# Attention of a tile rebuilt: all its scores at once over four row groups, the mask as a minimum, and one step of order for each engine

### Which function is being tuned?

```python
x = x + _L0_xattn_ref(_layernorm(x), ctx, ctx, ...)          # no mask
x = x + _L0_ffn_ref(_layernorm(x), ...)                      # 32 experts, 8 chosen of 4 groups, plus a shared expert
x = x + _L1_xattn_ref(_layernorm(x), ctx, ctx, mask, ...)
x = x + _L1_ffn_ref(_layernorm(x), ...)                      # layer norm, 8 experts, 2 chosen, residual
# attention, per sequence
scores = jnp.einsum('bhqd,bhkd->bhqk', query, key_h) * scale
scores = jnp.where(mask == 0, jnp.float32(-1000000000.0), scores)   # layer 1
attn = jax.nn.softmax(scores, axis=-1)
x = jnp.einsum('bhqk,bhkd->bhqd', attn, value)
x = x.transpose(0, 2, 1, 3).reshape(q.shape[0], -1, H * DK)
return x @ wo.T + bo
# router of layer 0, per token
scores = jax.nn.sigmoid(h @ gate_w.T); sc = scores + gate_bias
# ... best four groups of eight, best eight experts in them, weights normalised
shared = silu(h @ sh_gate.T) * (h @ sh_up.T) @ sh_down.T
```

### Which lines change?

The scores of a tile are now eight matmuls in a row, over the four groups of 32 rows and into four banks, the groups changing fastest, with one semaphore at the end. The probabilities of a group are turned into the bank that held its scores. Turning and values of tile i now stand in step i (the last group of values in step i+1), and the next scores wait until all four groups are copied back. Pairs of turned tiles (normed rows and h; attention and the shared expert's activations) are put side by side in one bank and copied by one instruction. The router's logits and the ranks share a bank with the values and output projection, and are read by one addition. Output projection, routing and places are each one step earlier in layer 0. In layer 1 the mask is a ceiling: 3e38 where it is set and -1e9 elsewhere, and the minimum with it is taken from the scores. The sums of the expert outputs for the next tiles move to the end of the step. The table of the experts holds weight addresses already multiplied.

```diff
--- before.py
+++ after.py
...
+        xhT = sb("xhT", [P, 2, KC, P])
+        xnT, hT = xhT[:, 0, :, :], xhT[:, 1, :, :]
+        asT = sb("asT", [P, 2, KC, P])
+        attnT, sactT = asT[:, 0, :, :], asT[:, 1, :, :]
...
         ps = [ctx.enter_context(nc.psum_tensor(f"ps{i}", [P, 512], F32)) for i in range(8)]
-        SC, PT, RB, AV, TP, QK, VO = ps[0:2], ps[2], ps[3], ps[4], ps[5], ps[6], ps[7]
+        SC, AV, TP, QK, VO = ps[0:4], ps[4], ps[5], ps[6], ps[7]
+        RB = VO[:, D:D + 2 * E0].rearrange("p (n e) -> p n e", n=2)
...
-                        src = SC[g % 2][:, n * P:(n + 1) * P] if l == 0 else probs[:, hd, :]
+                        src = SC[g][:, n * P:(n + 1) * P] if l == 0 else probs[:, hd, :]
...
-                    copy(probsT[:, g % 2, :, :].rearrange("p h t -> p (h t)"), PT[:]).then_inc(sem(f"pT_c{l}"), 1)
...
+                    copy(probsT[:, g % 2, :, :].rearrange("p h t -> p (h t)"), SC[g][:]).then_inc(sem(f"pT_c{l}"), 1)
+                def both(dst, first, second):
+                    a, b = (0 if first else D), (2 * D if second else D)
+                    return copy(dst[:].rearrange("p n c t -> p (n c t)")[:, a:b], TP[:, a:b])
...
+                    h_on = on[-2 - l]
+                    if on[1] or h_on:
+                        act.wait_ge(sem(f"eT_mm{l}"), i + 2)
+                        if h_on and on[-3 - l]:
+                            act.wait_ge(sem(f"rt_mm{l}"), i - 2 - l)
+                        both(xhT, on[1], h_on).then_inc(sem(f"eT_c{l}"), 1)
+                    if h_on:
+                        t = i - 2 - l
+                        j = odd if l == 0 else 1 - odd
+                        wait(act, f"scat{l}", (t - 1) * (16 * TOPN[l]))
+                        x = copy(hrows[j][:, 0:D], h[:])
+                        if l == 1:
+                            x = copy(hrows[j][:, D:D + 1], con[:, bass.ds(t + C_TOK, 1)])
+                        x.then_inc(sem(f"hs{l}"), 1)
+                    if on[0]:
+                        exps(i, 0)
+                        act.wait_ge(sem(f"v_mm{l}"), i + 1)
+                        copy(vv[:, :, 0:DK], VO[:, 0:D].rearrange("p (h d) -> p h d", d=DK)).then_inc(sem(f"v_c{l}"), 1)
+                        exps(i, 1)
+                        probs_back(i, 0)
+                    if on[-1] or (l == 0 and on[-3]):
+                        act.wait_ge(sem(f"mT_mm{l}"), i)
+                        if on[-2]:
+                            act.wait_ge(sem(f"o_mm{l}"), i - 1)
+                        if l == 0 and on[-4]:
+                            act.wait_ge(sem("sd_mm"), i - 3)
+                        both(asT, on[-1], l == 0 and on[-3]).then_inc(sem(f"mT_c{l}"), 1)
+                    if on[0]:
+                        exps(i, 2)
+                        probs_back(i, 1)
+                    if on[1]:
+                        q, k = qTs[l][1 - odd], kTs[l][1 - odd]
+                        act.wait_ge(sem(f"qk_mm{l}"), i + 2)
+                        for m in range(KC):
+                            for n, c in enumerate((C_EVEN, C_ODD)):
+                                act.activation(k[:, m, n, :], QK[:, m * P:(m + 1) * P], ACT.Identity,
+                                               bias=bkm[:, l, m, n:n + 1], scale=con[:, c:c + 1])
+                        for m in range(KC):
+                            x = act.activation(q[:, m, :], QK[:, D + m * P:D + (m + 1) * P], ACT.Identity,
+                                               bias=bq4[:, l, m:m + 1], scale=DK ** -0.5)
+                        x.then_inc(sem(f"qk_c{l}"), 1)
+                    if on[0]:
+                        exps(i, 3)
+                        probs_back(i, 2)
+                    if h_on:
+                        if l == 0:
+                            act.wait_ge(sem("ranked0"), i - 1)
+                            act.activation(rex[:], posm[:, 1, :], ACT.Exp, scale=-1.0).then_inc(sem("rexp0"), 1)
+                            act.wait_ge(sem("sg_mm"), i - 1)
+                            act.activation(tanh[:], QK[:, 0:D], ACT.Tanh, scale=0.5).then_inc(sem("tanh"), 1)
+                        else:
+                            act.wait_ge(sem("rmax"), i - 2)
+                            act.activation(rex[:, 0:E1], posm[:, 1, 0:E1], ACT.Exp, scale=1.0 / TEMP, bias=wsum[:, 2:3]).then_inc(sem("rexp1"), 1)
+                    if on[0]:
+                        probs_back(i, 3)
...
+            def places_read(l, t, rank, logit):
+                en = EN[l]
+                a, b = (0 if rank else 1), (2 if logit else 1)
+                dve.wait_ge(sem(f"rt_mm{l}"), t + 1)
+                plus = con[:, C_RANK + 2 * E0 * l:C_RANK + 2 * E0 * (l + 1)].rearrange("p (n e) -> p n e", n=2)
+                done(add(posm[:, a:b, 0:en], RB[:, a:b, 0:en], plus[:, a:b, 0:en]), f"ranked{l}")
...
                 def maxima(i, g):
-                    dve.wait_ge(sem(f"sc_mm{l}"), i * NG + g + 1)
-                    src = SC[g % 2][:].rearrange("p (h k) -> p h k", k=P)
+                    src = SC[g][:].rearrange("p (h k) -> p h k", k=P)
                     if l == 1:
                         pg = probs[:, g * HG:(g + 1) * HG, :]
-                        dve.wait_ge(sem("low"), i * NG + g + 1)
-                        dve.memset(waited[:], 0.0)
-                        done(dve.copy_predicated(pg, msk[:].unsqueeze(1).to_broadcast([P, HG, P]), src), "kept")
+                        link(dve.tensor_tensor(pg, src, ceil[:].unsqueeze(1).to_broadcast([P, HG, P]), ALU.min))
                         src = pg
                     dve.tensor_reduce(negmax[:, g * HG:(g + 1) * HG], src, AX.X, ALU.max, negate=True).then_inc(sem(f"max{l}"), 1)
...
                 def body(i, half, odd, on):
-                    if on[-2]:
-
...
-                        wait(dve, f"aT_mm{l}", i - 2)
+                    t = i - 1
+                    if on[0]:
+                        dve.wait_ge(sem(f"sc_mm{l}"), i + 1)
+                        for g in range(NG):
+                            maxima(i, g)
+                    if on[-1]:
+                        dve.wait_ge(sem(f"av_mm{l}"), i * NG)
+                        if on[-2]:
+                            dve.wait_ge(sem(f"mT_mm{l}"), i - 1)
                         av = AV[:, 0:H * VW].rearrange("p (h d) -> p h d", d=VW)
                         link(dve.reciprocal(rden[:].unsqueeze(2), av[:, :, DK:VW]))
                         mul(attn[:], av[:, :, 0:DK], rden[:].unsqueeze(2).to_broadcast([P, H, DK])).then_inc(sem(f"attn{l}"), 1)
...
+                    if on[2]:
+                        if l == 0:
+                            dve.wait_ge(sem("x0_in" if isinstance(i, int) and i + 2 < X0 else "x_in"), 16)
+                        variance(l, 0, xr(i + 2))
+                    if on[-2] and l == 1:
+                        if on[-3]:
+                            dve.wait_ge(sem("hs1"), i - 2)
+                        norm(1, 2, i - 2, h1[:], h[:]).then_inc(sem("hn"), 1)
+                    if on[-2 - l] or on[-3 - l]:
+                        places_read(l, i - 2 - l, on[-3 - l], on[-2 - l])
+                        if l == 1 and on[-3]:
+                            route1_max()
+                    if on[-3 - l]:
+                        places(l, i - 3 - l, 1 - odd if l == 0 else odd)
+                    if on[-1]:
+                        dve.wait_ge(sem(f"biased{l}"), i)
+                        dve.wait_ge(sem(f"o_mm{l}"), i)
                         done(add(xr(t), xr(t), VO[:, 0:D]), f"res{l}")
                         variance(l, 1, xr(t))
...
+                    if on[2]:
+                        if on[1]:
+                            dve.wait_ge(sem(f"eT_mm{l}"), i + 2)
+                        norm(l, 0, i + 2, xr(i + 2), xn[:]).then_inc(sem(f"xn{l}"), 1)
+                    if on[-2 - l]:
+                        (route0, route1)[l](i - 2 - l, odd if l == 0 else 1 - odd)
+                    if on[-1]:
+                        if l == 0:
+                            if on[-2]:
+                                dve.wait_ge(sem("hs0"), i - 1)
+                            norm(0, 1, t, xr(t), h[:]).then_inc(sem("h0"), 1)
+                        else:
+                            done(norm(1, 1, t, xr(t), h1[:]), "h1")
+                            variance(1, 2, h1[:])
+                    if on[-2] and l == 0:
+                        dve.wait_ge(sem("tanh"), i - 1)
                         if on[-3]:
...
+                            dve.wait_ge(sem("mT_mm0"), i)
                         link(dve.scalar_tensor_tensor(sact[:], tanh[:], 1.0, QK[:, 0:D], ALU.add, ALU.mult))
                         dve.scalar_tensor_tensor(sact[:], sact[:], 0.5, QK[:, D:2 * D], ALU.mult, ALU.mult).then_inc(sem("sact"), 1)
-
+                    if on[-3] and l == 0:
+                        dve.wait_ge(sem("sd_mm"), i - 2)
+                        add(xr(i - 3), xr(i - 3), VO[:, 0:D]).then_inc(sem("shared"), 1)
```

(166 more changed lines are left out.)

258 lines of the change are left out of this document (39 added, 219 removed).

### What does the profiler show before the change?

How to read it: one execution, slowest core, us unless ns; L and a number is a source line. 1 busy time by engine, 2 the same in 40 slices (tenths; PEclk the granted TensorE clock), 3 DMA queues, 4 the chain that set the end, 5 groups by cost and what they waited for, 6 DMA issues and landing times.

```text
span 1353.2 us, 26479 instructions
## 1 busy us (share of the span) xinstructions
PE 1204.6 (89%) x6792; PEld 1000.8 (74%) x6793; DVE 632.0 (47%) x2381; ACT 517.1 (38%) x1400; POOL 486.9 (36%) x657
## 2 busy tenths in 40 slices
PE   4999999998359999999679999999996499999995
PEld 3777787875247777777568888888875399999995
DVE  1256766766525666666424555566655111111111
ACT  1655555652022222222136565566662122222221
POOL 1005555546515555555401223333224122222221
PEclk9888999997679999999868888788875599999998
DMA  6323333332455555554523233232220466666666
GB/s 220 100 70 123 127 127 133 131 121 98 168 171 157 153 160 154 156 157 150 186 90 110 78 107 128 79 124 94 75 64 32 134 178 181 181 184 181 181 184 188
DMA packets 98207, 183.93 MB, mean 136 GB/s; under 512 B 15696, under 2 KB 61648, under 8 KB 95696
## 3 DMA queue, kind: packets, MB, share of 16 engines
q1 hardware_dynamic: 75504, 131.23, 31.9%
q0 software_dynamic: 19776, 48.98, 11.4%
q10 hardware_dynamic: 2880, 3.17, 0.7%
HBM read 124.59 MB, written 60.83 MB: 137 GB/s over the span
## 4 chain that ended last, share of the span: by engine, by line
PE 61%; issue 21%; POOL 9%; DMA 2%; SPq 2%; DVE 1%; ACT 1%; POOLq 1%; DVEq 0%; ACTq 0%
PE ps L945 21%; PE ps L988 10%; PE ps L976 9%; PE ps L1065 6%; PE ps L939 6%; PE ps L996 4%; POOL acc L481 4%; PE ps L1127 4%; POOL slots L471 2%; POOL lists L423 2%; DMA lists<-hrows,gpos 1%; SPq L260 1%; DMA arena<-in_wsd 0%; POOL rstd L410 0%; DMA arena<-slots 0%
## 5 line engine op out<-in xcount | busy, mean ns | idle before, releaser
L423 POOL DMA_INDIRECT lists<-hrows,gpos x160 | 157.8, 986 | 73.2 <-issue 73.2
L945 PE MATMUL ps<-arena 128*128 (+1 forms) x588 | 143.2, 387 | 12.7 <-DMA arena<-in_wsd 12.7
L976 PEld LDWEIGHTS ps<-vv,probsT 128*128 128x128 f32 x1024 | 137.3, 208 | 23.1 <-issue 18.5
L471 POOL DMA_INDIRECT slots<-probsT,ids x144 | 140.4, 975 | 33.5 <-issue 29.5
L945 PEld LDWEIGHTS ps<-attnT,arena 128*128 128x128 f32 x1184 | 145.8, 194 | 6.7 <-ACT attnT L493 1.8
L945 PE MATMUL ps<-attnT,arena 128*128 128x128 f32 x1184 | 146.5, 278 | 2.4 <-DMA arena<-in_w 2.4
L410 POOL TENSOR_TENSOR rstd<-vare,con 128x1 f32<-128x1 f32 x80 | 46.5, 582 | 281.4 <-DVE vare L653 280.9
L976 PE MATMUL ps<-vv,probsT 128*128 128x17 f32 x1024 | 140.4, 273 | 0.1
L1153 PE MATMUL ps<-arena,probsT 128*128 x576 | 136.2, 379 | 0.0
L945 PEld LDWEIGHTS ps<-arena 128*128 128x128 f32 x588 | 107.2, 192 | 25.0 <-issue 12.4
L1153 PEld LDWEIGHTS ps<-arena,probsT 128*128 128x128 f32 x576 | 103.9, 190 | 11.1
(11 more groups left out here) (208 smaller groups left out, 2090.2 us busy)
## 6 DMA issues: line engine op xcount, KB each, us to landing
arena<-in_w SPq DMA_DIRECT2D x152, 256.0 KB, 2.9
arena<-lists SPq DMA_DIRECT2D x152, 160.0 KB, 2.5
arena<-slots SPq DMA_DIRECT2D x16, 1024.0 KB, 6.0
arena<-in_we SPq DMA_DIRECT2D x16, 768.0 KB, 4.3
arena<-in_w SPq DMA_DIRECT2D x16, 512.0 KB, 4.1
arena<-lists SPq DMA_DIRECT2D x39, 134.0 KB, 2.1
ctxk<-in_ctx SPq DMA_DIRECT2D x32, 128.0 KB, 2.3
ctxv<-in_ctx SPq DMA_DIRECT2D x32, 128.0 KB, 2.1
```

What stands on the lines that cost most here:

```text
L423: pool.indirect_dma_start(out=lists[l], out_offset=bass.IndirectOffsetOnAxis(ap=gpos[:, k:k + 1], axis=0), in_=hrows[odd][:, 0:ROWS[l]], i ...
L471: pool.indirect_dma_start(out=slots, out_offset=bass.IndirectOffsetOnAxis(ap=ids0[:, 2 * j + k:2 * j + k + 1], axis=0), in_=yo0[j][:, k * ...
L945: mm = pe.matmul(dst, lhs(c), rhs(c), start=c == 0, stop=c == KC - 1)
L976: mm = pe.matmul(AV[:, hd * VW:(hd + 1) * VW], probsT[:, g % 2, n, :], vv[:, hd, :], start=True, stop=True)
```

### What were the times without the change?

| what | number |
| --- | --- |
| median of three runs | 1370.8 us (1360.88 to 1377.74) |
| the profiled execution | 1354.83 us, its span 1353.2 us |
| mean granted clock of TensorE | 0.893 |
| TensorE matmuls, weight loads, VectorE, ScalarE, GpSimd busy | 89%, 74%, 47%, 38%, 36% |
| layer 0, exponentials of a group of four heads | 1.14 us (ScalarE) |
| layer 0, places of a tile, from its first to its last operation | 207.43 to 210.30 us (VectorE) |
| layer 0, one product 128x128 by 128x256 over two chunks | 1.11 us (TensorE) |
| layer 1, masked copy of a group, beside its maximum | 0.73 us, 0.69 us (VectorE) |
| layer 1, 750 to 950 us: turns of the normed rows, two for each tile | 20, so 20.0 us for a tile |

### What did the forecast say?

TensorE was taken to bound attention before, VectorE's chain layer 0 after, with TensorE near the bound in layer 1. The sum was 1371 + 45 - 10 - 17 - 5 = 1384 us, range 1325 to 1430.

### Faster or slower?

Change in run time: +5.2%.

The changed kernel takes 1422.3 us (median of four, 1416.26 to 1428.04) against 1365.84 beside it (median of four, 1356.26 to 1377.74). The ratio is 1.0517, 95% interval 1.0435 to 1.06: slower by 5.2%. Every ratio here compares fast executions only, so it isn't the quotient of the medians (1422.3 / 1365.84 = 1.041; the ratio puts the kernel before at 1422.3 / 1.0517, about 1352 us), and of the changed kernel with h early the trace is of a slow execution (1470.99 us, where its two fast ones took 1444.88 and 1458.72).

A forecast was written before the change was run, and what follows sets the result against it.

The forecast's parts named there:

- That TensorE bounds both layers before, and VectorE's chain layer 0 after: Attention: TensorE busy 260 of 260 us in both stretches before; after, VectorE's chain bounds layer 0, TensorE nearly bounds layer 1.
- That a tile of layer 0 would take 21.3 us, +45 us in all: Layer 0 attention: 13 + 5 + 0.4 + 0.5 + 2.4 = 21.3 us a tile against 17.7, put at +45 us over 16 tiles.
- Scores of a tile at 2.4 us, as only neighbouring row groups overlap: TensorE, both layers: a tile's scores fall from 4.4 to about 2.4 us, with only neighbouring row groups overlapping.
- One step fewer in the drain, -10 us: Attention's drain, counted with layer 0: one step fewer saves about 10 us.
- Layer 1 at 19 instead of 20 us a tile, -17 us: Layer 1 attention: routing is short and TensorE stays near the bound, about 19 us a tile instead of 20, -17 us.
- Multiplied addresses, -5 us in the experts: Experts: weight addresses already multiplied in the table save perhaps 5 us.
- The way to the other side: Attention: four row groups side by side, scores 1.1 us, tiles 17.7 (layer 0) and 18 (layer 1), about 1320 us; no separate chance.

### Why was the prediction half right: the way and the kind of loss, not the size?

The main cause of the measured outcome is that in layer 0 the changed order closes a tile's whole chain inside one step: scores, exponentials, the router's logits, places, residual, routing, h, and then the turn of h, which TensorE makes ahead of the next scores. A tile took 18.0 us before and takes 24.8 now, and attention of layer 0 ends 83 us later (443.0 instead of 359.7). Three parts make the 24.8. The chain at TensorE's full clock takes 20.9 us, read from the one tile of the kernel with the copy of h late whose scores ran at it. TensorE's wait of 3.8 us for h is followed by work at half the clock, at the head of the next chain, and that adds 3.1. ScalarE's copy of h, which stands ahead of the exponentials and waits for eight indirect stores, adds 0.8. With the copy moved behind the exponentials and h normed ahead of the routing, the tile takes 21.3 us, and the ratio to the kernel before falls from 1.0517 to 1.0171. The copy alone brings only 1% (1.041), and h alone makes it worse (1.0738), since its power then delays the stores. With the shared expert's activation also ahead of the routing the tile takes 20.3 us, and the ratio is 1.0139. The routing, 5 us between the residual and the next maxima, is then the longest piece left; that is read from the trace, and no run moved it.

- **That TensorE bounds both layers before, and VectorE's chain layer 0 after**: right as to kind. TensorE's busy share in layer 0 went from all of the time to 77%, and no engine is full. The links of the chain were well priced too. With the copy of h late, one tile had its scores at the full clock: its logits came 8.1 us behind the end of the scores (about 8 in the forecast), and the next scores began 20.9 us behind its own (21.3).
- **That a tile of layer 0 would take 21.3 us, +45 us in all**: this is the step that failed. A tile took 24.8, the distance from the first to the last of the 16 tiles grew by 88.7 us (274.2 to 362.9), and layer 0's attention lost 83. The sum put two things at nothing. The larger is the clock. It priced TensorE's part at the full clock, but TensorE's waits of 3 to 4 us for h are followed by work at 1.2 GHz (the scores 2.09 us instead of 1.15, values 1.89 instead of 1.06), and this work leads to the router's logits, which VectorE waits for. With the copy of h late, a tile whose scores ran at the full clock reached its logits after 9.25 us and took 20.9, and the tiles whose scores ran at half reached them after 12.3 us and more and took 24.0: 3.1 us. In the Trainium skill, "TensorE: Matmul & The Clock Gate", Part 1, TensorE falls to 1.2 GHz after idling and returns after sustained work; the rows behind the wait of 3.83 us agree. The smaller is the loop through GpSimd and the stores: 26.2 us from one copy of h to the next in one tile, of which 12.3 go from the places to the end of the last store and 1.6 to its landing. The copy's waits on stores went from 8.3 to 96.6 us over the whole execution, but most of that was covered by TensorE's slow work: with the copy late a tile still took 24.0 us, so the loop adds 0.8. It would cost more at the full clock, where TensorE waited 3.12 us for the exponentials behind it. The forecast also slipped in its own arithmetic: 21.3 against 17.7 is 3.6 us, which in 16 tiles is 58 us and not 45, and its total would have been 1397 instead of 1384 us.
- **Filling that wait with matmuls** moved the low clock and did not remove it. With the late copy and seven added matmuls, the kernel gained 16.5 us in layer 0. The logits came 9.3 to 9.9 us behind the start of the scores, but the clock fell later in the tile. Where it fell for long, the added matmuls still ran when h was ready, 2.9 us ahead of its turn, and those tiles took 23.9 us.
- **Scores of a tile at 2.4 us, as only neighbouring row groups overlap**: wrong, to the good side. The eight matmuls take 1.08 us from start to start, against 4 x 1.06 before, and 1.10 with both matmuls of a row group issued one behind the other. The estimate of 21.3 us would have been 20.0 with it, against the 20.9 of the tile at the full clock. The Trainium skill, in "TensorE: Matmul & The Clock Gate", Part 3, has matmuls in distinct row groups run concurrently and gives 3.07 times for four of them at 512 columns; here, at 256 columns in float32, it is 4 x 1.06 / 1.08 = 3.9.
- **One step fewer in the drain, -10 us**: did not come. From the last tile's division to the expert tables it was 33.4 us before and 34.5 after.
- **Layer 1 at 19 instead of 20 us a tile, -17 us**: the sum came near (-16.2) by luck, from other parts. The 20.0 came from counting turns in a stretch of 200 us; from division to division a middle tile took 20.8 us, and it kept them. The distance from the first to the last tile shrank by 8.5, 10.2 were won ahead of the first tile, and 2.4 lost behind the last. TensorE's busy time there fell from 248.8 to 217.6 us in 250, and waits took its place, 32.1 us of them for exponentials.
- **Multiplied addresses, -5 us in the experts**: not seen. The experts of layer 1 took 294.4 us before and 295.0 after, and those of layer 0 303.3 in both, from their tables to their last product.
- **The way to the other side**, side by side scores bringing about 1320 us: the scores did that, and the time went up all the same, since they were not what a tile waited for.
- **The chances**: that the time stays within 2% had 0.38 and that it grows by more 0.37. The measured time lies near the upper end of the range, and the cause that took it there, the clock, was not among the reasons given.

What stays open is why the clock falls in tiles without a long wait, as it did in the run with the filled wait, and which wait holds a middle tile of layer 1 at 20.8 us though TensorE has less to do there; no run opened one.

### What carries over to other kernels?

When work that was spread over two steps is drawn into one, write out every loop that leads from a step to the next, through all engines and through what the stores must release, and not only the engine that looks busiest. A copy into a buffer that an earlier store still reads belongs as late in the list as its reader allows, never ahead of the work that leads to that store. And price the waits of TensorE twice: once as time, and once as slow matmuls behind them, where those stand on the chain. A wait of one engine can be covered by the slowness of another, so open waits together as well as one by one; here the two gave 47 us of layer 0 together, and 9 and a loss alone. If a wait is filled with added work, see in the trace that the engine is free again when what it waited for is ready.

### What did the hardware show that was not expected?

- Eight float32 matmuls with 32 rows each, over four row groups and four banks, take 1.08 us from start to start where the groups change fastest (1.15 us in the profile with the last end) and 1.10 where they change slowest (1.17 us).
- With its long wait filled, TensorE fell to 1.2 GHz later in the same tile, behind waits of 1.5 us and less: from 95 to 98 us in one tile, from 160 to 169 us in another with the same list of work. It was busy for 232 of 250 us there, and its mean granted clock was 0.82, no higher than in the run where the wait was empty (0.84).
